# Experts of layer 0: the weights become the stationary operand of the up products, and rows are gathered four tiles ahead

**Profile.** How to read it: one execution, slowest core, us unless ns; L and a number is a source line. 1 busy time by engine, 2 the same in 40 slices (tenths; PEclk the granted TensorE clock), 3 DMA queues, 4 the chain that set the end, 5 groups by cost and what they waited for, 6 DMA issues and landing times. The chain is left out here.

```text
span 1940.2 us, 47883 instructions
## 1 busy us (share of the span) xinstructions
PE 1713.9 (88%) x13670; PEld 1249.3 (64%) x13671; DVE 1253.4 (65%) x2664; ACT 1070.8 (55%) x3153; POOL 885.9 (46%) x1239
## 2 busy tenths in 40 slices
PE   2199999999999999999979789989985999997599
PEld 1067777777777777777745455555554777775376
DVE  5577778777777877777855244444444788886543
ACT  3377777777777777777756222222222565554233
POOL 2176777677677767767700111111112556553000
PEclk9699999999999999999989899999997999998799
DMA  5111111011101101110125111111111111110011
GB/s 166 64 33 28 25 35 34 19 35 35 28 24 35 35 21 32 35 30 23 50 97 180 40 46 51 51 49 49 49 49 42 43 49 41 48 41 20 20 37 38
DMA packets 108710, 88.57 MB, mean 46 GB/s; under 512 B 48129, under 2 KB 99074, under 8 KB 108674
## 3 DMA queue, kind: packets, MB, share of 16 engines
q1 hardware_dynamic: 102146, 70.27, 12.5%
q0 software_dynamic: 6528, 17.83, 3.4%
HBM read 61.84 MB, written 26.21 MB: 45 GB/s over the span
## 5 line engine op out<-in xcount | busy, mean ns | idle before, releaser
L1319 POOL DMA_INDIRECT e_rows<-y,e_now x72 | 68.3, 949 | 397.3 <-DVE e_now L1454 397.0
L962 ACT ACTIVATE score<-score,nb,rqT 128x128 f32<-128x128 f32 x512 | 224.4, 448 | 1.3 <-DVE nb L788 1.3
L434 POOL TENSOR_TENSOR q<-q 128x512 f32<-128x512 f32 x128 | 159.1, 1275 | 19.8 <-DVE q L766 19.8
L1433 ACT ACTIVATE e_iThi<-e_turn_i 128x512 f16<-128x512 f32 x72 | 43.0, 597 | 217.3 <-PE e_turn_i L1378 217.3
L805 DVE TENSOR_TENSOR attnT_lo<-outp,attnT_hi 128x512 f16<-128x512 f32 x128 | 87.7, 685 | 104.9 <-ACT attnT_hi L976 104.9
L1463 DVE TENSOR_TENSOR e_iTlo<-e_turn_i,e_iThi 128x512 f16<-128x512 f32 x72 | 49.8, 692 | 158.4 <-ACT e_iThi L1433 158.4
L636 PE MATMUL outp<-wo_hi,attnT_hi 128*128 128x256 f16 x512 | 139.9, 273 | 1.4 <-DVE attnT_lo L805 1.4
L636 PE MATMUL outp<-wo_hi,attnT_lo 128*128 128x256 f16 x512 | 139.6, 273 | 0.0
L636 PE MATMUL outp<-wo_lo,attnT_hi 128*128 128x256 f16 x512 | 139.6, 273 | 0.0
L626 PE MATMUL outp<-PT,v 128*128 128x256 f32 x512 | 131.8, 380 | 3.8 <-DVE attnT_lo L805 3.8
L603 PE MATMUL score<-kT,qT 128*128 128x128 f32 x1024 | 135.2, 275 | 0.0
(11 more groups left out here) (318 smaller groups left out, 5314.5 us busy)
## 6 DMA issues: line engine op xcount, KB each, us to landing
sorted<-e_result SPq DMA_DIRECT2D x72, 128.0 KB, 1.7
split_b_stage<-in_e_w SPq DMA_DIRECT2D x16, 512.0 KB, 4.1
raw<-rope_tables SPq DMA_DIRECT2D x192, 32.0 KB, 2.0
xt<-in_x SPq DMA_DIRECT2D x32, 128.0 KB, 2.3
ctx<-in_ctxT SPq DMA_DIRECT2D x32, 128.0 KB, 2.2
rope_tables<-table SPq DMA_DIRECT2D x4, 1024.0 KB, 4.4
xres<-in_x SPq DMA_DIRECT2D x32, 128.0 KB, 2.1
y<-yn SPq DMA_DIRECT2D x32, 128.0 KB, 1.7
```

The lines of the kernel that those rows point to most:

```text
L434: pool.tensor_tensor(y, y, z, ALU.add).then_inc(po_add, 1)
L962: i = act.activation(part, part, ACT.Exp, bias=nb[:, w % 2, m:m + 1], scale=rqT[:, w // 2, pair:pair + 1], accum_out=es[:, w % 2, m:m + 1])
L1319: pool.indirect_dma_start(rows[:, k, :], None, y1, bass.IndirectOffsetOnAxis(ap=now[:, k:k + 1], axis=0)).then_inc(rows_in[k], 16)
```

**Starting point.**

- median of 3 runs: 1942.37 us (1938.79 to 1945.37)
- the profiled execution: 1942.01 us, span 1940.2 us
- PE, matmuls, whole span: 1713.9 us (88%), 13670 instructions
- DVE, ACT, POOL: 1253.4 us (65%), 1070.8 us (55%), 885.9 us (46%)
- mean granted clock of TensorE: 0.967
- experts 0: from about 1085 to 1478 us of the span
- register operations at the products' line L1354: 826 ALU_OP of 32 ns and 326 FUSED_REGOPS of 46 ns

**Reference program.**

```python
x = x + jnp.tanh(g_xattn[0]) * _L0_xattn_ref(_layernorm(x), ctx_2048, ...)
x = x + jnp.tanh(g_ffn[0]) * _L0_ffn_ref(_layernorm(x), ...)
x = x + jnp.tanh(g_xattn[1]) * _L1_xattn_ref(_layernorm(x), ctx_2048, ...)
x = x + jnp.tanh(g_ffn[1]) * _L1_ffn_ref(_layernorm(x), ...)

def _L0_ffn_ref(x, gate_kernel, w0_kernel, w1_kernel, wo_kernel):
    gate_logits = jnp.einsum('bsd,de->bse', x, gate_kernel)
    top_k_weights, top_k_indices = jax.lax.top_k(gate_logits, TOP_K)
    top_k_weights = jax.nn.softmax(top_k_weights.astype(jnp.float32), axis=-1).astype(x.dtype)
    one_hot = jax.nn.one_hot(top_k_indices, NUM_EXPERTS, dtype=x.dtype)
    combine = jnp.einsum('bsk,bske->bse', top_k_weights, one_hot)
    h0 = jnp.einsum('bsd,edm->bsem', x, w0_kernel)
    h1 = jnp.einsum('bsd,edm->bsem', x, w1_kernel)
    inter = jax.nn.silu(h0) * h1
    return jnp.einsum('bse,bsem,emd->bsd', combine, inter, wo_kernel)
```

**Modification.** The up products take the weights as the stationary operand: for each of 4 blocks of 128 inner columns, 6 matmuls of 128 moving columns (the tokens of the tile), each with a 128x128 weight block. So the inner values come out with their columns on the partitions, which is what the product down needs, and the transposes of the inner rows and their two PSUM banks are left out; the high and low parts of the inner values are made from SBUF. The freed banks double `turn_x` and `down`. The rows have four slots, GpSimd gathers straight from `index` in 72 written-out steps, and VectorE's index copies are gone. On TensorE, the turns of the rows of t+1 stand between the two up products. The end of VectorE's part, which becomes the shared `walk`, is left out below.

```diff
--- before.py
+++ after.py
@@ -1261,22 +1261,19 @@
         sb = lambda name, shape, dt=F32: ctx.enter_context(nc.sbuf_tensor(name, shape, dt))
         ps = lambda name: ctx.enter_context(nc.psum_tensor(name, [P, 512], F32))
         sem = lambda name: ctx.enter_context(nc.semaphore("e0_" + name))
-        now = sb("e0_now", [P, 2], I32)
-        rows = sb("e0_rows", [P, 2, D])
+        SLOTS = 4
+        rows = sb("e0_rows", [P, SLOTS, D])
         xT = [sb(f"e0_xT{h}", [P, 2, D], F16) for h in ("hi", "lo")]
         silu = sb("e0_silu", [P, 2, F0])
         inter = sb("e0_inter", [P, 2, F0])
         iT = [sb(f"e0_iT{h}", [P, 2, F0], F16) for h in ("hi", "lo")]
         result = sb("e0_result", [P, 2, D])
-        turn_x = ps("e0_turn_x")
+        turn_x = [ps(f"e0_turn_x{k}") for k in range(2)]
         up0 = [ps(f"e0_up0{k}") for k in range(2)]
         up1 = [ps(f"e0_up1{k}") for k in range(2)]
-        turn_i = [ps(f"e0_turn_i{k}") for k in range(2)]
-        down = ps("e0_down")
-        rows_in = [sem(f"rows_in{k}") for k in range(2)]
+        down = [ps(f"e0_down{k}") for k in range(2)]
+        rows_in = [sem(f"rows_in{k}") for k in range(SLOTS)]
         rows_out = [sem(f"rows_out{k}") for k in range(2)]
-        po_turn = sem("po_turn")
-        dv_now = sem("dv_now")
         pe_x = sem("pe_x")
         ac_x = sem("ac_x")
         dv_x = sem("dv_x")
@@ -1284,12 +1281,12 @@
         pe_up1 = sem("pe_up1")
         ac_silu = sem("ac_silu")
         dv_inter = sem("dv_inter")
-        pe_i = sem("pe_i")
         ac_i = sem("ac_i")
         dv_i = sem("dv_i")
         pe_down = sem("pe_down")
         dv_down = sem("dv_down")
         block = ctx.enter_context(nc.Block())
+
         def done(t, ago=0):
 
             return t + 3 - ago
@@ -1310,15 +1307,12 @@
 
         @block.gpsimd
         def _(pool):
-            with pool.Fori(0, J // 2) as n:
-                for k in range(2):
-
-                    pool.wait_ge(dv_now, done(n * 2 + k))
-                    pool.wait_ge(pe_x, done(n * 2 + k, 2))
-                    pool.sem_inc(po_turn, 1)
-                    pool.indirect_dma_start(rows[:, k, :], None, y1,
-                                            bass.IndirectOffsetOnAxis(ap=now[:, k:k + 1], axis=0)
-                                            ).then_inc(rows_in[k], 16)
+            for t in range(J):
+                if t >= SLOTS:
+                    pool.wait_ge(pe_x, done(t, SLOTS))
+                pool.indirect_dma_start(rows[:, t % SLOTS, :], None, y1,
+                                        bass.IndirectOffsetOnAxis(ap=index[:, t:t + 1], axis=0)
+                                        ).then_inc(rows_in[t % SLOTS], 16)
 
         @block.sync
         def _(sp):
@@ -1334,85 +1328,87 @@
 
         @block.tensor
         def _(pe):
-            for s in (pe_x, pe_up0, pe_up1, pe_i, pe_down):
+            for s in (pe_x, pe_up0, pe_up1, pe_down):
                 pe.sem_inc(s, 2)
-
-            def turn_rows(t, n, k):
-                pe.wait_ge(rows_in[k], n * 16 + 16)
-
-                pe.wait_ge(ac_x, done(t, 1))
-                pe.wait_ge(dv_x, done(t, 1))
+            trio = ((0, 0), (0, 1), (1, 0))
+
+            def turn_rows(t, k, slot, turns):
+                pe.wait_ge(rows_in[slot], turns * 16 + 16)
+
+                pe.wait_ge(dv_x, done(t, 2))
                 for c in range(DC):
-                    i = pe.transpose(turn_x[:, c * P:(c + 1) * P], rows[:, k, c * P:(c + 1) * P], ident[:, :])
+                    i = pe.transpose(turn_x[k][:, c * P:(c + 1) * P], rows[:, slot, c * P:(c + 1) * P], ident[:, :])
                 i.then_inc(pe_x, 1)
 
-            def product(bank, k, left, right, chunks, width, e):
-
-
-                trio = [(c, a, b) for c in range(chunks) for a, b in ((0, 0), (0, 1), (1, 0))]
-                for q, (c, a, b) in enumerate(trio):
-                    i = pe.matmul(bank[:, 0:width], left[a][:, k, c * P:(c + 1) * P],
-                                  right[b][:, bass.ds(e * (chunks * width) + c * width, width)], start=(q == 0),
-                                  stop=(q == len(trio) - 1))
+            def up(bank, k, w, e):
+
+                for f in range(FC):
+                    for c in range(DC):
+                        for a, b in trio:
+                            i = pe.matmul(bank[:, f * P:(f + 1) * P],
+                                          w[a][:, bass.ds(e * (DC * F0) + (c * F0 + f * P), P)],
+                                          xT[b][:, k, c * P:(c + 1) * P], start=(c == 0 and a + b == 0),
+                                          stop=(c == DC - 1 and a == 1))
                 return i
 
+            def product_down(bank, k, e):
+
+                for f in range(FC):
+                    for a, b in trio:
+                        i = pe.matmul(bank[:, 0:D], iT[a][:, k, f * P:(f + 1) * P],
+                                      wo[b][:, bass.ds(e * (FC * D) + f * D, D)], start=(f == 0 and a + b == 0),
+                                      stop=(f == FC - 1 and a == 1))
+                return i
+
             def expert_of(t):
 
 
                 return pe.value_load(expert[0:1, bass.ds(t, 1)], min_val=0, max_val=E0 - 1)
 
-            def step(t, n, k, up, rest, more, e_before, e, ahead=False):
+            def step(t, k, slot, turns, upward, rest, more, e_before, e, ahead=False):
                 e_next = None
-                if up:
+                if upward:
                     pe.wait_ge(ac_x, done(t))
                     pe.wait_ge(dv_x, done(t))
 
                     pe.wait_ge(ac_silu, done(t, 2))
-                    product(up0[k], k, xT, w0, DC, F0, e).then_inc(pe_up0, 1)
-                if rest:
-                    pe.wait_ge(dv_inter, done(t, 1))
-
-                    pe.wait_ge(ac_i, done(t, 3))
-                    pe.wait_ge(dv_i, done(t, 3))
-                    for c in range(FC):
-                        i = pe.transpose(turn_i[1 - k][:, c * P:(c + 1) * P], inter[:, 1 - k, c * P:(c + 1) * P],
-                                         ident[:, :])
-                    i.then_inc(pe_i, 1)
-                if up:
-
-                    pe.wait_ge(dv_inter, done(t, 2))
-                    product(up1[k], k, xT, w1, DC, F0, e).then_inc(pe_up1, 1)
+                    up(up0[k], k, w0, e).then_inc(pe_up0, 1)
                 if ahead:
                     e_next = expert_of(t + 1)
                 if more:
-                    turn_rows(t + 1, n + k, 1 - k)
+                    turn_rows(t + 1, 1 - k, slot, turns)
+                if upward:
+
+                    pe.wait_ge(dv_inter, done(t, 2))
+                    up(up1[k], k, w1, e).then_inc(pe_up1, 1)
                 if rest:
                     if e_before is None:
                         e_before = expert_of(t - 1)
                     pe.wait_ge(ac_i, done(t, 1))
                     pe.wait_ge(dv_i, done(t, 1))
 
-                    pe.wait_ge(dv_down, done(t, 2))
-                    product(down, 1 - k, iT, wo, FC, D, e_before).then_inc(pe_down, 1)
+                    pe.wait_ge(dv_down, done(t, 3))
+                    product_down(down[1 - k], 1 - k, e_before).then_inc(pe_down, 1)
                 return e_next
 
-            turn_rows(0, 0, 0)
-            step(0, 0, 0, True, False, True, None, expert_of(0))
-
-            def steps(t, n, count):
+            turn_rows(0, 0, 0, 0)
+            step(0, 0, 1, 0, True, False, True, None, expert_of(0))
+
+            def steps(t, q, count):
 
                 before, e = None, expert_of(t)
                 for m in range(count):
-                    e_next = step(t + m, n + (m + 1) // 2, (m + 1) % 2, True, True, True, before, e, ahead=m < count - 1)
+                    e_next = step(t + m, (m + 1) % 2, (m + 2) % SLOTS, q + (m + 2) // SLOTS, True, True, True, before, e,
+                                  ahead=m < count - 1)
                     before, e = e, e_next
 
             with pe.Fori(0, (J - 2) // 4) as q:
-                steps(q * 4 + 1, q * 2, 4)
+                steps(q * 4 + 1, q, 4)
             if (J - 2) % 4:
-                steps(J - 3, J // 2 - 2, 2)
+                steps(J - 3, (J - 4) // 4, 2)
             e = expert_of(J - 1)
-            step(J - 1, J // 2 - 1, 1, True, True, False, None, e)
-            step(J, J // 2, 0, False, True, False, e, None)
+            step(J - 1, 1, None, None, True, True, False, None, e)
+            step(J, 0, None, None, False, True, False, e, None)
 
         @block.scalar
         def _(act):
@@ -1423,14 +1419,14 @@
                 act.wait_ge(pe_x, done(t))
 
                 act.wait_ge(pe_up1, done(t, 2))
-                act.activation(xT[0][:, k, :], turn_x[:, 0:D], ACT.Copy).then_inc(ac_x, 1)
+                act.activation(xT[0][:, k, :], turn_x[k][:, 0:D], ACT.Copy).then_inc(ac_x, 1)
 
             def step(t, n, k, up, rest, more):
                 if rest:
-                    act.wait_ge(pe_i, done(t, 1))
```

(34 more changed lines are left out.)

**Effect.** Change in run time: +3.2%.

The changed kernel takes 2007.27 us (median of 4 runs, 2006.96 to 2009.07), against 1943.87 us for the kernel before (4 runs): a ratio of 1.0323, with a 95% interval of 1.0305 to 1.0342. It is 63 us slower, and the predicted 1923 us and its range up to 1972 us are both missed.

The account below looks back on a forecast made before the run. TensorE was taken to bound the layer 0 experts stage. Savings of 32 and 30 us less 8 us for short pairs gave 1888 us; 35 us charged for register operations made 1923 us, with 1880 to 1972 holding it 8 times in 10.

Parts of the forecast that it names:

- The four turns of the inner rows go, 32 us.: Experts of layer 0: the four turns holding TensorE 0.44 us a tile disappear, saving 32 us in all.
- Rows asked for four tiles ahead save 30 us.: Experts of layer 0: asking four tiles ahead ends nearly all real waiting for gathered rows (91.2 us as counted), saving 30 us.
- The 48 short pairs take 2.7 us a tile, 8 us more than the 12 long matmuls.: Up products: 48 pairs 0.056 us apart take 2.7 us a tile against 2.58 for twelve products, costing 8 us in all.
- The register operations give back 35 us, as 0.03 of their 0.078 us for three pairs is not hidden.: TensorE's sequencer: 40 address operations a tile instead of 16, partly hidden behind short pairs; middle case costs 35 us.
- the sum: Layer 0 experts: 32 + 30 - 8 = 54 us saved, 1888 us; with 35 us charged for register operations, 1923 us.
- the strongest way to the other side: TensorE's sequencer: no register operations hidden, 90 us come back, about 1978 us; chance of slower by over 0.3% was 0.28.

**Why the prediction was wrong.**

It forecast 1923 us and faster; measured were 2007.27 us, 63 us slower than before. The cause is the work of TensorE's sequencer, which hands the array its instructions: the register operations that work out the weights' addresses, and the load of the expert's number into a register. It is shown by three variants of the changed kernel. With the up products at fixed addresses, and the load kept in every tile, it took 1863.8 us. With the load taken out and the register operations kept (in 68 of the 72 tiles) it took 1935.8 us. With one load for all tiles, and 2 operations a tile left of 40, it took 1856.9 us. So the register operations cost 78.9 us by themselves (1856.9 to 1935.8), the load without those of the up products 6.9 us (1856.9 to 1863.8, and in that 6 operations a tile of the product down), and both together 150.4 us (1856.9 to 2007.3).

- "The four turns of the inner rows go, 32 us." Right: 0.437 us a tile stood there before, 31 us in all, and nothing in the changed kernel answers to it.
- "Rows asked for four tiles ahead save 30 us." Right: 0.47 us a tile, 34 us, stood ahead of the turn of the rows and went. Put alone into the kernel before, this part saved 21 us (1944.1 to 1922.9), since there 0.11 us a tile came up behind the turn: with the rows in time, VectorE's low part of the inner rows is what the product down waits for, and its first weight load starts 0.16 to 0.23 us after VectorE ends, in all 72 tiles. In the changed kernel that wait does not arise, as the second up product stands ahead of the product down: from VectorE's end to that weight load pass 2.5 us or more in 71 of the 72 tiles.
- "The 48 short pairs take 2.7 us a tile, 8 us more than the 12 long matmuls." Right for pairs that the sequencer can feed: with fixed addresses the two products take 1.345 + 1.345 = 2.690 us, against 2.59 us for twelve long ones at 0.216 us. The Trainium skill, "TensorE: Matmul & The Clock Gate", section "Wait — 56ns, not 53.3ns?", gives 55.6 ns from start to start for back-to-back matmuls of 128 columns at full clock; the trace agrees (0.056 us), here with a weight load for each.
- "The register operations give back 35 us, as 0.03 of their 0.078 us for three pairs is not hidden." This is a step that failed, in size. Once the lead gained behind the product down is used up, after the first two groups of three, a group takes 0.23 to 0.25 us instead of 0.168, so that the two operations are laid bare nearly whole. (Three of four of them are the short kind of 32 ns, so two take 0.071 us on average, not 0.078.) The operations cost 78.9 us, more than twice the charge.
- The other failure, as large, is a term that the sum did not hold: what happens to the rest of the sequencer's work when its lead is gone. The load of the expert's number (a register load of 0.3 us, a bounds check of 0.15 us and an assertion, 0.7 us from first to last) stood in the program before. There it was hidden behind long matmuls ahead of the turn of the rows (with the rows asked for earlier no gap was left at that place), and only at the start of each turn of the loop, every fourth tile, about 1 us stood bare, some 17 us in all. In the changed kernel that stays, and behind 24 pairs whose addresses are being worked out the load leaves 0.9 to 1.0 us of gap in three tiles of four, and up to 0.8 us more ahead of the first product down of each turn of the loop. With the load taken out 71.4 us came back. Even the strongest way to the other side that was named, nothing of the operations hidden, 1978 us, left this out.
- Without the load and the operations the change is a gain: the kernel at 1856.9 us is 4.5% below the kernel before. That is 31 us less than the sum had without its charge for the operations (1888 us), as the stall at the loop's start (17 us) and some 10 us behind the turn of the rows went too, and the wait for rows was 34 us and not 30. So the miss adds up: 1923 - 31, + 44 for the operations (79 instead of 35), + 71 for the load, is 2007 us. The form of the matmuls is no loss; the way in which their addresses are made is.

**What to carry to other kernels.**

When a change cuts long matmuls into short ones, count the sequencer's work for each array microsecond as well as the array's: register operations, loads into registers, checks. Here 40 operations a tile instead of 16, and a register load that was no longer hidden, turned a gain of over 4% into a loss of 3%. A cost that is hidden because the sequencer is ahead of the array is not free: ask what else hides behind the same lead (here a register load worth at most 7 us alone and 71 us once the lead was gone). Working out addresses once, for as long as the register's value holds, took both costs away, here with one value for the whole loop; no run did it with a new value for each expert.

**What the runs showed of the hardware.**

- Two register operations (32 or 46 ns each) among three pairs of weight load and matmul (128 columns each) make the three take 0.23 to 0.25 us instead of 0.168. A weight load whose address comes from a register that is already worked out runs at the full 0.168 us.
- Costs of the sequencer did not add here: 79 us for the register operations and 7 us for the load, each measured without the other, became 150 us together.
- The load of a value into a register of TensorE's sequencer takes 0.30 us itself (median) and 0.7 us with its check and assertion; where it was not hidden, the array stood for 0.9 to 1.0 us from one matmul start to the next. The Trainium skill, "DMA: Bandwidth & Descriptors", section "Latency and other measured facts", gives a floor of about 600 ns for `tensor_load`; here the rows of that instruction show 297 to 493 ns, and the measurement decides.
- A wait that the profile calls "issue" can be a wait for another engine: the first weight load of the product down stood idle for 0.25 us by "issue", and started 0.16 us after VectorE's last input for it was done.
